# Count matrix turned block by block during both attention stages and stored, read back by rows; register loads without range checks

**Profile.** One profiled execution on the slowest core, in us unless ns is written; L12 is line 12 of the kernel. 1 busy time (PEld: TensorE's weight loads), 2 busy tenths in 40 slices (PEclk: granted clock), 3 DMA queues, 4 the chain that ended last, 5 costly groups with the idle time before them and its releaser, 6 DMA issues. The chain is left out here.

```text
span 4230.1 us, 75279 instructions
## 1 busy us (share of the span) xinstructions
PE 3192.0 (75%) x15479; PEld 2041.2 (48%) x15480; DVE 2910.1 (69%) x7447; ACT 1789.3 (42%) x4360; POOL 1743.6 (41%) x1766
## 2 busy tenths in 40 slices
PE   3788888588888747777677775877776676697997
PEld 2444444344444526544445443754454444497444
DVE  5677776777777463788878887288878877633446
ACT  1677776577777422333333321333333331233322
POOL 2777774677777001544444430254444442000000
PEclk8899999799999978899998996899989998798999
DMA  4566664376666102554545430354445452002672
GB/s 134 183 217 215 211 207 148 103 224 216 215 210 209 57 24 93 158 142 131 146 128 142 134 106 13 120 148 136 139 135 141 135 140 77 25 19 57 156 171 66
DMA packets 272624, 574.27 MB, mean 136 GB/s; under 512 B 116449, under 2 KB 156054, under 8 KB 272406
## 3 DMA queue, kind: packets, MB, share of 16 engines
q0 software_dynamic: 119808, 385.20, 31.4%
q1 hardware_dynamic: 149088, 183.77, 14.2%
q10 hardware_dynamic: 3510, 3.20, 0.2%
HBM read 450.45 MB, written 121.58 MB: 135 GB/s over the span
## 5 line engine op out<-in xcount | busy, mean ns | idle before, releaser
L1472 POOL DMA_INDIRECT rows<-dram_kv,src_idx x832 | 788.5, 948 | 1010.3 <-PE bank L1536 630.7
L674 POOL DMA_INDIRECT rows<-dram_x_parts,src_idx x832 | 871.2, 1047 | 324.1 <-issue 235.3
L697 PE MATMUL bank<-src_onehot_a,dst_onehot_a 128*128 128x512 fp8e4 (+1 forms) x3640 | 806.6, 357 | 32.0 <-DVE acc L811 31.9
L1493 PE MATMUL bank<-queries,node_edge 128*128 x1664 | 574.6, 433 | 179.7 <-ACT node_edge L1583 166.6
L1536 PE MATMUL bank<-rows,edge_node 128*128 128x264 f32 x1664 | 622.7, 461 | 93.9 <-DVE acc L1741 90.8
L811 DVE TENSOR_TENSOR acc<-bank,acc 128x257 f32 (+1 forms) x832 | 348.7, 419 | 236.9 <-PE bank L716 189.9
L1493 PEld LDWEIGHTS bank<-queries,node_edge 128*128 128x128 f32 x1664 | 337.6, 214 | 282.9 <-issue 225.5
L697 PEld LDWEIGHTS bank<-src_onehot_a,dst_onehot_a 128*128 128x128 bf16 x3640 | 325.0, 98 | 296.5 <-issue 62.3
L1583 ACT COPY node_edge<-bank 128x512 f32<-128x512 f32 x208 | 121.9, 586 | 673.3 <-PE bank L1483 673.3
L1536 PEld LDWEIGHTS bank<-rows,edge_node 128*128 128x128 f32 x1664 | 296.6, 210 | 187.6 <-DVE acc L1741 123.0
L792 DVE TENSOR_SCALAR src_onehot_a<-node_halves,slot_half,slot_one 128x1600 uint16<-128x1600 uint16 x520 | 372.7, 718 | 0.0
(11 more groups left out here) (290 smaller groups left out, 4773.1 us busy)
## 6 DMA issues: line engine op xcount, KB each, us to landing
dram_edge_counts<-row_counts SPq DMA_DIRECT2D x104, 800.0 KB
acc<-dram_edge_counts SPq DMA_DIRECT2D x50, 800.0 KB
rows<-dram_x_parts,src_idx POOLq DMA_INDIRECT x832
rows<-dram_kv,src_idx POOLq DMA_INDIRECT x832
dram_kv<-kv_out SPq DMA_DIRECT2D x50, 260.0 KB, 2.0
masks<-dram_segment_masks SPq DMA_DIRECT2D x104, 96.2 KB
dram_x_parts<-rows SPq DMA_DIRECT2D x5, 960.0 KB, 4.0
dram_x_parts<-x_parts SPq DMA_DIRECT2D x25, 192.0 KB, 1.8
```

What stands on the lines that cost most here:

```text
L674: pool.indirect_dma_start(t.rows[:, slot, j, 0:3 * width // 2], None, table, bass.IndirectOffsetOnAxis(t.src_i[:, k:k + 1], 0)).then_inc(g ...
L697: mm = pe.matmul(counts(c), dst_onehot[:, ring, n, :], src_onehot[:, ring, n, :].bitcast(F8)[:, edges(c)], start=c in ON_DVE and n == 0, s ...
L1472: pool.indirect_dma_start(t.rows[:, slot, j, :], None, d.kv, bass.IndirectOffsetOnAxis(t.src_i[:, k:k + 1], 0)).then_inc(gathered[slot], 16)
L1493: pe.matmul(t.ps[1 + j // 2 % 2][:, j % 2 * D:(j % 2 + 1) * D], onehot_t[:, j // HG, j % HG, :], t.q[:, bass.ds(bin_ * D, D)], start=True, ...
```

**Old kernel.**

| what | before |
|---|---|
| time, median of 3 runs | 4237.37 us (4233.93 to 4239.81) |
| profiled execution: its time / its span | 4231.85 us / 4230.1 us |
| busy, share of the span: TensorE, VectorE, ScalarE, GpSimd | 75%, 69%, 42%, 41% |
| mean granted TensorE clock | 0.914 |
| first and last matmul of the neighbour stage start at | 3905.7 us, 4162.4 us |
| 4000 to 4100 us (neighbour stage): TensorE, VectorE, ScalarE busy | 95.52, 44.69, 30.33 us |
| the same: DMA busy share, moved | 0.70, 168 GB/s |
| 2760 to 3560 us (most of the second attention stage): TensorE, VectorE, ScalarE, GpSimd busy | 573.09, 650.69, 256.31, 364.31 us |
| the same: DMA busy share, moved | 0.48, 135 GB/s |

**Task.**

```python
x = _layernorm(x + L0(x, edge_index))   # mean over incoming edges, dense, relu
x = _layernorm(x + L1(x, edge_index))   # mean over incoming edges, two dense, batch norm
x = _layernorm(x + L2(x, src, dst))     # two attention layers over the edges, then an MLP
x = _layernorm(x + L3(x, edges))        # neighbour sums

# L3
verts_w1 = verts @ w1_w.T + w1_b                        # 3125 x 128
src = concatenate([edges[:, 1], edges[:, 0]])
dst = concatenate([edges[:, 0], edges[:, 1]])           # each edge counts in both directions
neighbor_sums = segment_sum(verts_w1[src], dst)
out = verts @ w0_w.T + w0_b + pad(neighbor_sums)

# L2, one attention layer, for every edge and head
e = sum(q[dst] * k[src]) / sqrt(32)
a = exp(e - segment_max(e, dst)[dst])
agg = segment_sum(v[src] * a / segment_sum(a, dst)[dst], dst)
```

**Patch.** Both attention stages carry an extra job beside their own work. In batch b a quarter of a block row of the counts (7 or 6 blocks of 128 x 128) is loaded, widened to 32 bits on ScalarE, turned on TensorE in two halves through bank 0, the bank of the turned one-hots, narrowed to 16 bits by ScalarE and stored into a second matrix `d.counts_turned`; 52 batches make 13 block rows per stage. The neighbour stage loads a block row of each matrix, adds them with one instruction on VectorE and multiplies. `places` loads its registers without the range check, and the table is clamped to the range when it is made.

```diff
@@ constants
+QUARTERS = ((0, 7), (7, 6), (13, 6), (19, 6))
+QUARTER = 7
@@ build_tables
+            done(dve.tensor_scalar(bin_row[:, :], bin_f[0:1, :], 0.0, float(NB - 1), ALU.max, ALU.min))
+            dve.tensor_copy(t.bins[:, :], bin_row[:, :])
+            dve.tensor_scalar(t.acc_at[:, :], bin_row[:, :], float(W), None, ALU.mult)
@@ places
-    return nc.values_load_multi_w_load_instructions(table[0:1, bass.ds(k, count)], engines=[engine],
-                                                    min_val=0, max_val=top)[1]
+    return nc.values_load_multi_w_load_instructions(
+        table[0:1, bass.ds(k, count)], engines=[engine], min_val=0, max_val=top,
+        skip_runtime_bounds_check_because="the table was clamped to this range when it was made")[1]
 
@@ attend
+        counts_in = ctx.enter_context(nc.sbuf_tensor(f"counts_in{layer}", [P, 2, QUARTER * P], U16))
+        counts_wide = sb("counts_wide", [P, QUARTER * P])
+        counts_out = ctx.enter_context(nc.sbuf_tensor(f"counts_out{layer}", [P, 2, QUARTER * P], U16))
...
+        def quarter(slot):
+            first, blocks = QUARTERS[slot]
+            return slice(first * P, (first + blocks) * P), blocks
+
+        def count_rows(b, slot):
+            return b * (P // SLOTS) + (layer * (NBATCH // SLOTS) * P - slot * (P // SLOTS))
+
         @block.sync
         def _(sp):
+            def load_counts(b, slot):
+                if in_loop(b) or b >= 2:
+                    sp.wait_ge(wide_ready, b - 1)
+                    sp.sem_inc(waited_by_sync, 1)
+                cols, blocks = quarter(slot)
+                sp.dma_start(counts_in[:, slot % 2, 0:blocks * P], d.edge_counts[bass.ds(count_rows(b, slot), P), cols]
+                             ).then_inc(counts_loaded[slot % 2], 16)
+
+            def store_counts(b, slot):
+                sp.wait_ge(counts_kept, 2 * (b + 1))
+                sp.sem_inc(waited_by_sync, 1)
+                cols, blocks = quarter(slot)
+                sp.dma_start(d.counts_turned[cols, bass.ds(count_rows(b, slot), P)].rearrange("(c p) n -> p c n", p=P),
+                             counts_out[:, slot % 2, 0:blocks * P].rearrange("p (c n) -> p c n", c=blocks)
+                             ).then_inc(counts_stored[slot % 2], 16)
+
             def step(i, slot):
+                if has_batch(i):
+                    load_counts(i, slot)
+                if has_batch(i - 1):
+                    store_counts(i - 1, (slot - 1) % SLOTS)
+                if not has_batch(i):
+                    return
                 if in_loop(i) or i >= 2:
                     sp.wait_ge(seg_max_ready, i - 1)
                 sp.dma_start(masks[:, slot % 2, :], d.masks[bass.ds(i * G, G), :, :].rearrange("k h n -> (k h) n")
                              ).then_inc(fresh_loaded[slot % 2], 16)
                 sp.dma_start(links[:, slot % 2, 0:2 * G], d.links[bass.ds(i * 2 * G, 2 * G)].partition_broadcast(H)
                              ).then_inc(fresh_loaded[slot % 2], 16)
-            over_batches(sp, step)
+            over_batches(sp, step, lag=1)
+            sp.wait_ge(counts_stored[0], NBATCH // 2 * 16)
+            sp.wait_ge(counts_stored[1], NBATCH // 2 * 16)
...
+                if in_loop(b) or b >= 1:
+                    pe.wait_ge(counts_kept, 2 * b - 1 + half)
                 for j in range(HG):
                     mm = pe.transpose(turned_bank[:, j * P:(j + 1) * P], onehot[:, slot, half * HG + j, :],
                                       t.ident[:, :])
                 mm.then_inc(onehot_turned, 1)
+
+            def turn_counts(b, slot, half):
+                if half == 0:
+                    pe.wait_ge(wide_ready, b + 1)
+                if half == 0 or in_loop(b) or b < NBATCH - 1:
+                    pe.wait_ge(onehot_t_copied, 2 * b + 2 + half)
+                else:
+                    pe.wait_ge(counts_kept, 2 * b + 1)
+                pe.sem_inc(waited, 1)
+                blocks = quarter(slot)[1]
+                for n in range(half * HG, min(blocks, (half + 1) * HG)):
+                    mm = pe.transpose(turned_bank[:, n % HG * P:(n % HG + 1) * P], counts_wide[:, n * P:(n + 1) * P],
+                                      t.ident[:, :])
+                mm.then_inc(counts_turned, 1)
...
+                    if j == 2 and has_batch(i - 1):
+                        turn_counts(i - 1, (slot - 1) % SLOTS, 0)
+                    if j == 6 and has_batch(i - 1):
+                        turn_counts(i - 1, (slot - 1) % SLOTS, 1)
...
+            def widen_counts(b, slot):
+                act.wait_ge(counts_loaded[slot % 2], (b - slot % 2) * 8 + 16)
+                if in_loop(b) or b >= 1:
+                    act.wait_ge(counts_turned, 2 * b)
+                act.sem_inc(waited_by_scalar, 1)
+                n = quarter(slot)[1] * P
+                act.copy(counts_wide[:, 0:n], counts_in[:, slot % 2, 0:n]).then_inc(wide_ready, 1)
+
+            def keep_counts(b, slot, half):
+                act.wait_ge(counts_turned, 2 * b + half + 1)
+                if half == 0 and (in_loop(b) or b >= 2):
+                    act.wait_ge(counts_stored[slot % 2], (b - slot % 2) * 8)
+                act.sem_inc(waited_by_scalar, 1)
+                blocks = quarter(slot)[1]
+                lo, hi = half * HG * P, min(blocks, (half + 1) * HG) * P
+                act.copy(counts_out[:, slot % 2, lo:hi], turned_bank[:, 0:hi - lo]).then_inc(counts_kept, 1)
...
+                    if j == 0 and has_batch(i - 1):
+                        widen_counts(i - 1, (slot - 1) % SLOTS)
+                    if j == 3 and has_batch(i - 1):
+                        keep_counts(i - 1, (slot - 1) % SLOTS, 0)
+                    if j == 7 and has_batch(i - 1):
+                        keep_counts(i - 1, (slot - 1) % SLOTS, 1)
@@ neighbour_sums
+    at = 2 * NP
+    into, out_of = ([flat[:, at + (2 * n + par) * (NP // 2):at + (2 * n + par + 1) * (NP // 2)].bitcast(U16)
+                     for par in range(2)] for n in range(2))
+    t.sums = flat[:, 2 * at:2 * at + NP]
...
+                    sp.wait_ge(both_ready, b - 1)
                 sp.dma_start(into[b % 2], d.edge_counts[b * P:(b + 1) * P, :]).then_inc(into_loaded[b % 2], 16)
+                sp.dma_start(out_of[b % 2], d.counts_turned[b * P:(b + 1) * P, 0:NP]).then_inc(out_of_loaded[b % 2], 16)
+
+        @block.vector
+        def _(dve):
+            for b in range(NB):
+                dve.wait_ge(into_loaded[b % 2], 16 * (b // 2 + 1))
+                dve.wait_ge(out_of_loaded[b % 2], 16 * (b // 2 + 1))
                 if b >= 2:
+                    dve.wait_ge(row_done, b - 1)
+                dve.tensor_tensor(both[b % 2], into[b % 2], out_of[b % 2], ALU.add).then_inc(both_ready, 1)
+            dve.wait_ge(row_done, NB)
+            for c, (at, n) in enumerate(CHUNKS):
+                if c % 2:
+                    dve.tensor_copy(t.sums[:, at:at + n], t.ps[c][:, 0:n]).then_inc(kept, 1)
+
+        @block.tensor
+        def _(pe):
+            for b in range(NB):
+                pe.wait_ge(both_ready, b + 1)
+                for c, (at, n) in enumerate(CHUNKS):
+                    mm = pe.matmul(t.ps[c][:, 0:n], t.z[:, b * SUP:(b + 1) * SUP], both[b % 2][:, at:at + n],
+                                   start=b == 0, stop=b == NB - 1)
+                mm.then_inc(row_done, 1)
...
@@ kernel
+    d.counts_turned = scratch("counts_turned", (NP, NP + P), U16)
```

More of the change, by code:

```diff
@@ L312, in build_tables @@
         bin_f = sb("bin_f", [P, K])
+        bin_row = sb("bin_row", [1, K])
         no_pair = sb("no_pair", [P, K])
@@ L477, in _ @@
             done(dve.tensor_tensor(bin_f[:, :], t.ps[1][:, 0:K], base[:, :], ALU.add))
-            dve.tensor_copy(t.bins[:, :], bin_f[0:1, :])
-            dve.tensor_scalar(t.acc_at[:, :], bin_f[0:1, :], float(W), None, ALU.mult)
+            done(dve.tensor_scalar(bin_row[:, :], bin_f[0:1, :], 0.0, float(NB - 1), ALU.max, ALU.min))
+            dve.tensor_copy(t.bins[:, :], bin_row[:, :])
+            dve.tensor_scalar(t.acc_at[:, :], bin_row[:, :], float(W), None, ALU.mult)
             dve.tensor_scalar(no_pair[:, :], t.ps[2][:, 0:K], -1.0, 1e6, ALU.add, ALU.mult)
@@ L1383, in attend @@
         shrink_less_1 = sb("shrink_less_1", [1, H])
+        counts_in = ctx.enter_context(nc.sbuf_tensor(f"counts_in{layer}", [P, 2, QUARTER * P], U16))
+        counts_wide = sb("counts_wide", [P, QUARTER * P])
+        counts_out = ctx.enter_context(nc.sbuf_tensor(f"counts_out{layer}", [P, 2, QUARTER * P], U16))
+        counts_loaded = [sem(f"counts_loaded{p}") for p in range(2)]
+        wide_ready = sem("wide_ready")
+        counts_turned = sem("counts_turned")
+        counts_kept = sem("counts_kept")
+        counts_stored = [sem(f"counts_stored{p}") for p in range(2)]
         gathered = [sem(f"gathered{s}") for s in range(SLOTS)]
@@ L1418, in attend @@
         waited = sem("waited")
+        waited_by_sync = sem("waited_by_sync")
```

(18 more changed lines are left out.)

**Forecast.** The prediction took TensorE to bound the neighbour stage and VectorE attention. It summed 4237 - 95 - 120 - 20 = about 4002 us, say 4005, with cases from near 3920 to near 4110 us and about 4290 us if slower.

**Effect.** New time over old: 0.9169, so faster.

The changed kernel takes 3887.09 us (median of 4 runs, 3876.15 to 3889.97) against 4237.17 us before: a ratio of 0.9169, 95% interval 0.9151 to 0.9188. The profiled execution has a span of 3887.8 us, 342.3 us under the one before.

What follows compares the result with a forecast made beforehand.

Steps and rivals of the forecast that it cites:

- forecast 120 us less: Attention stages: VectorE could gain 170 us in 104 batches without range checks; three quarters counted, 120 us.
- the ceiling: Attention: VectorE is the bound; its two stops hold checks of some 0.8 us each, 1.6 us per batch, 170 us.
- a quarter off for the turns: Attention: TensorE gets 1.05 us of turns per batch but had a quarter of the stage idle, so three quarters counted.
- The feared case: Attention: shared bank puts turns and two ScalarE copies on every batch's path, 232 us, ending about 4290 us; slower 0.08.
- attention breaking even: Attention stages gain nothing from the change; the kernel's time is then near 4110 us.
- the full 170 us: Attention: the checks give all they cost, 170 us in 104 batches; the kernel's time is then near 3920 us.
- forecast 95 us less: Neighbour stage: without turning, 25 block rows of 6.6 us, 168 us with filling, 95 us less.
- what set its pace before: Neighbour stage before: TensorE sets the pace, 163.2 us of sums and 105.2 us of turning in about 262 us.
- the term for the sums: Neighbour stage: sums left on TensorE after the change, 163.2 / 25 = 6.5 us per block row.
- 240 GB/s and 6.7 us per block row: Neighbour stage: loads of 1.6 MB in whole rows come near this rate and time, so loads and sums tie.
- forecast 20 us less: Aggregation: the checks fall away there too, but VectorE's waits end with TensorE, so 20 us.

**Why the prediction was right in direction and too small.**

The change made the kernel faster by 350 us mainly because the register loads lost their range checks: with the unchecked loads alone the kernel took 3963.5 us, 274 us less than before; with everything but the unchecked loads it took 4198.1 us, 39 us less.

**Attention (both stages, from the first to the last query matmul), forecast 120 us less, measured 184.** The step that failed most is the ceiling. The prediction took VectorE as the bound, counted the checks in VectorE's own two stops per batch (1.6 us per batch, 170 us) as all that could be won, and took a quarter off for the turns. Two things were missing.

- The stops shrank by more than the checks. VectorE's idle time for issue at these two places fell from 213 us to 22 us, 0.1 us per stop: the load behind the check, 0.34 us at least, now hides in large part as well.
- TensorE makes two checked loads per batch too, ahead of its queries, and these were on the path. With the checks put back on TensorE alone the attention stretch took 1817.5 us against 1687.5 us after the change; on VectorE alone 1924.5 us; on both 1957.6 us. With the turns in place, freeing TensorE alone gave 33 us, VectorE alone 140 us, both 270 us, so the two savings do not add up. The reading that fits is that the two engines feed each other within a batch, and freeing one uncovers the other's stop. The trace before put 227.5 us of idle time ahead of the queries to issue (84.4 us after), nearly all of it the weight loads', and the prediction used VectorE's stops alone.

The turns were the other half of the misjudgement. They are some 109 us of TensorE's work (104 batches of 1.05 us), and made the stages 36 us longer with the loads unchecked, 86 us with them checked. So the sum was 220 us from the loads less 36 us for the turns. The feared case, in which the shared bank puts turns and copies on every batch for 232 us, did not come about. Two of the prediction's other times do not follow from its terms: attention breaking even gives 4237 - 95 - 20 = 4122 us (it says 4110), and the full 170 us give 3952 us (it says 3920).

**Neighbour stage, forecast 95 us less, measured 116.** That taking the turns out would win the stage was right: with whole rows loaded but still turned it stayed at 257 us. The step that failed is what set its pace before. The prediction said TensorE, because 163.2 us of sums and 105.2 us of turns made up the stage. The timeline before shows a loop instead: the kernel before turns every piece (up to four blocks) into the same bank, and the next turns wait until VectorE's addition has emptied it.

```profile
4055.71 0.63 PE L2127 MATMUL bank<-ident,rows 128*128 128x128 f32 x4
...
4056.17 1.02 PE L2132 MATMUL bank<-rows,supports 128*128 128x512 f32 x2
4056.38 0.69 DVE L2113 TENSOR_TENSOR rows<-bank,acc 128x512 f32<-128x512 f32 x1 [0.81 <-PE bank L2127]
...
4057.21 0.30 PE L2127 MATMUL bank<-ident,rows 128*128 128x128 f32 x1
...
4057.35 0.39 PE L2132 MATMUL bank<-rows,supports 128*128 128x128 f32 x2
...
4057.55 0.29 DVE L2113 TENSOR_TENSOR rows<-bank,acc 128x128 f32<-128x128 f32 x1 [0.48 <-PE bank L2127]
...
4057.99 0.63 PE L2127 MATMUL bank<-ident,rows 128*128 128x128 f32 x4 [0.25 <-DVE rows L2113]
```

VectorE's addition starts 0.67 us after the four turns start, takes 0.69 us, and the next turns start 0.14 us after it ends, which makes the 1.50 us per piece. This holds after 172 of the stage's 175 additions (0.14 or 0.15 us), behind the short sums of 128 columns too, where TensorE plainly stood idle. So TensorE waited for VectorE as VectorE waited for TensorE, and the sums ran inside that wait. Their 163.2 us count part of it: a record of 512 columns is 0.59 us long in both kernels, but back to back the next one starts after 0.43 us, so a pair between turns counts 1.02 us where 0.86 us would do. TensorE's own part of the 1.50 us is then some 0.46 + 0.86 = 1.32 us (an estimate from these starts), close to the pace but not what set it; that the records of sums and turns added up to about the stage's length was luck. After the change the same 350 matmuls took 138.3 us in a stage of 140.9, and TensorE does set the pace: the term for the sums was 25 us too large. The loads, put at 240 GB/s and 6.7 us per block row, came at 294 GB/s between 3720 and 3780 us, that is 1.64 MB in 5.6 us, just the pace of the sums.

The Trainium skill, "DMA: Bandwidth & Descriptors", Specifications, says that transfers under 512 bytes do not reach the line rate. The trace agrees in so far as small pieces cost the engines more time for the same bytes: at 168 and 169 GB/s the DMA engines were busy for a share of 0.70 with half of the bytes in 256-byte pieces, and 0.46 with whole rows. But that was not what bounded the stage: loading the column in pieces without turning it cost only 7 us.

**Aggregation, forecast 20 us less, measured 40.** Here the prediction read that VectorE's waits end with TensorE and took the checks as largely hidden; that step failed. TensorE's waits, in turn, ended with VectorE's additions: 119.7 us in 191 waits before, 17.0 us in 28 after. The source view of the additions before:

```profile
who waited for it (us, times):
  PEld bank L712: 183.1, 236
  PE bank L712: 119.7, 191
```

And after:

```profile
who waited for it (us, times):
  PEld bank L717: 106.7, 97
...
  PE bank L717: 17.0, 28
```

So here too two engines wait for each other, and on this reading a stop of one comes back to it as a wait for the other. With the checks put back on VectorE alone, aggregation went from 1245.7 us to 1288.2 us, all of the gain.

**The clock.** The mean granted clock between 1750 and 2250 us was 0.92 before and 0.97 after. It was 0.97 with the unchecked loads alone and 0.90 with the turning alone, so it followed the stops more than the added work. How much of the 184 us is owed to the clock stays open: no run separated it from the stops. An upper estimate: over the whole attention stretch the mean was 0.90 before and 0.94 after, so the time at the lower of the two levels (1.2 against 2.4 GHz) cost at most 0.10 x 1871.7 = 187 us before and 0.06 x 1687.5 = 101 us after, if TensorE had work all the while: some 90 us less. The same clock can be part of why the two savings do not add up. The means were 0.88 with both engines checked, 0.88 with VectorE alone and 0.91 with TensorE alone checked; with the clock's cost taken off by the same estimate, some 30 and 70 us apart stand against some 140 us together.

**What to carry to other kernels.**

When two engines wait for each other in a loop, count the sequencer's stops of both; a fix on one engine may show its worth only when the other's is gone too (33 and 140 us alone, 270 us together). Busy times that add up to the length of a stage do not show that their engine sets its pace: look whether each piece starts at a fixed distance from another engine's end (here 0.14 us). A range check on a register load is work of the engine's sequencer, here about 0.2 us per value, and it can lie on the path; with it gone the load itself could hide too. Work moved into another stage can cost less than its busy time, here 36 us of some 109, and the price depends on the waits around it (86 us with the checks in place).

**What the runs showed of the hardware that was not expected.**

- A group's busy time is not a floor: the same 350 matmuls counted 163.2 us between turns and 138.3 us back to back, because their records overlap when they follow on each other.
- The DMA share is not a share of a ceiling. With the column loaded in pieces it read 1.18 while 280 GB/s moved, and with whole rows 0.80 at 294 GB/s. The rate per share was the same for one size of piece (168 / 0.70 = 240 and 280 / 1.18 = 237 GB/s with pieces, 169 / 0.46 and 294 / 0.80 both 367 GB/s with whole rows), so the prediction's 240 GB/s was neither a ceiling for pieces nor a rate for rows.
- An unchecked load of four registers has a longer median on VectorE (0.53 us against 0.35 us), and yet VectorE stands still for it less.
